# Accumulator of tokens times keys in two banks, key sum in a bank of its own, queries of pairs 1 to 3 placed later

## What was changed

The accumulator of tokens times keys moves from one bank to a half of bank 6 and a half of bank 5, and ScalarE copies each half by its own instruction and signal; `form_kv` goes through the halves in that order. The key sum gets bank 4, so `sum_keys` no longer waits for the copy and is placed ahead of the last tile of the accumulation; `form_mix`, which writes bank 4, now waits for VectorE's product that reads the key sum. On TensorE the queries of pair 1 move from ahead of the accumulation to either side of `form_mix`, those of pair 2 to either side of the first tokens and gate, and those of pair 3 into step 0 of the experts. The query steps of ScalarE and VectorE, the splits of the expert weights (one piece more for GpSimd, one fewer for VectorE) and the load of the output weights move with them.

```diff
--- before.py
+++ after.py
@@ -38,7 +38,7 @@
 
 GROUPS = [slice(0, GC + 2 * C)] + [slice(GC + 2 * g * C, GC + 2 * (g + 1) * C) for g in (1, 2, 3)]
 PIECES = [(0, 0), (1, 0), (0, 1), (1, 1), (0, 2), (1, 2), (0, 3), (1, 3)]
-DVE_PIECES = (0, 1, 2, 3, 4, 5)
+DVE_PIECES = (0, 1, 2, 4, 6)
 
 
 def need(engine, semaphore, count):
@@ -164,12 +164,13 @@
         k_banks = q_banks = banks[0:4]
         expert_banks = banks[0:EXPERT_BANKS]
         p_be = banks[3]
-        turn_banks = banks[4:6]
+        p_wmean = banks[4]
         p_o, p_tq = banks[4], banks[5]
-        p_xk, p_kv = banks[6], banks[7]
+        xk_banks = (banks[6], banks[5])
+        p_kv = banks[7]
         p_tn, p_g = banks[6], banks[7]
         p_bkq, p_bog = banks[6], banks[7]
-        p_ksum = banks[6][:, C:2 * C]
+        p_ksum = banks[4][:, 0:C]
         p_sixth = banks[6][:, 0:C]
         mix_banks = (p_o, p_kv)
         G_EXP = GC + C + 2
@@ -259,8 +260,8 @@
             sp.dma_start(wv_t[:, :, :], wv).then_inc(ld_wv, 16)
             load_experts(0)
             load_experts(1)
+            sp.dma_start(wo_raw[:, :, :], wo).then_inc(ld_wo, 16)
             load_experts(2)
-            sp.dma_start(wo_raw[:, :, :], wo).then_inc(ld_wo, 16)
             load_experts(3)
             for t in range(TILES - 1):
                 sp.wait_ge(y_set, t + 1)
@@ -408,13 +409,13 @@
             add_up_keys(2)
             add_up_keys(3)
             fold_keys()
+            experts_low(3)
+            scale_tokens(0)
             dot_queries(1)
-            scale_tokens(0)
+            experts_low(5)
             scale_queries(1)
-            gp.wait_ge(qz_dve, 1)
-            experts_low(6)
+            scale_tokens(1)
             experts_low(7)
-            scale_tokens(1)
             dot_queries(2)
             for s in range(TILES):
                 step(s)
@@ -432,12 +433,14 @@
                 act.wait_ge(bias_spread, 2)
                 act.activation(b_og[:, :], p_bog[:, 0:C + E + 1], ACT.Copy).then_inc(bias_set, 1)
 
-            def output_weights():
+            def output_weight_means():
                 act.wait_ge(ld_wo, 16)
                 act.wait_ge(const_set, CONSTS)
                 for k in range(K2):
                     act.activation(wo_c[:, k, 0:C], wo_raw[:, k], ACT.Copy, scale=-1.0 / C,
                                    accum_out=wo_c[:, k, C:C + 1]).then_inc(wo_mean, 1)
+
+            def output_weights():
                 for k in range(K2):
                     act.wait_ge(wo_mean, k + 1)
                     act.activation(wo_c[:, k, 0:C], wo_raw[:, k], ACT.Identity, bias=wo_c[:, k, C:C + 1]).then_inc(wo_set, 1)
@@ -478,8 +481,9 @@
                 act.activation(k_sum[:, :], p_ksum, ACT.Copy).then_inc(k_sum_set, 1)
 
             def products_out():
-                act.wait_ge(keys_added, PAIRS)
-                act.activation(xk[:, :], p_xk[:, :], ACT.Copy).then_inc(xk_set, 1)
+                for c in range(K2):
+                    act.wait_ge(keys_added, c + 1)
+                    act.activation(xk[:, c * C:(c + 1) * C], xk_banks[c][:, 0:C], ACT.Copy).then_inc(xk_set, 1)
 
             def mix_out():
                 for d in range(K2):
@@ -572,27 +576,28 @@
             normalise(2)
             keys_exp(2)
             normalise(3)
-            queries_exp(0)
             keys_exp(3)
             experts_high(0)
             experts_high(1)
+            queries_exp(0)
+            output_weight_means()
+            key_sums_out()
+            products_out()
+            output_weights()
             experts_high(2)
             experts_high(3)
-            experts_high(4)
-            queries_exp(1)
-            products_out()
-            key_sums_out()
-            output_weights()
-            experts_high(5)
-            experts_high(6)
             mix_out()
             queries_out(0)
             mix_high()
+            queries_exp(1)
+            experts_high(4)
             token_power(0)
             tokens_high(0)
-            queries_exp(2)
+            experts_high(5)
             token_power(1)
             gate_exp(0)
+            queries_exp(2)
+            experts_high(6)
             experts_high(7)
             queries_exp(3)
             for s in range(TILES):
@@ -607,7 +612,7 @@
             def weights_in(n):
                 dve.wait_ge(w_mean_done, n + 1)
                 for k in range(K2):
-                    dve.tensor_tensor(kq_w[n][:, k], turn_banks[n][:, 0:C], wkq_t[:, n, k], ALU.add).then_inc(w_set_in, 1)
+                    dve.tensor_tensor(kq_w[n][:, k], p_wmean[:, 0:C], wkq_t[:, n, k], ALU.add).then_inc(w_set_in, 1)
 
             def biases_low():
                 dve.wait_ge(be_hi_set, 1)
@@ -780,9 +785,14 @@
 
             def step(s):
                 gate_choice(s)
+                if s == 0:
+                    queries_map(2)
                 add(s, 0, x2[:, s % 4])
                 if s > 0:
                     add(s, 1)
+                if s == 0:
+                    experts_low(6)
+                    queries_in(3)
                 if real(s + 1):
                     tokens_low(s + 1)
                 if s % 2 == 0 and real(s + 2):
@@ -847,34 +857,30 @@
             keys_out(2)
             keys_map(1)
             keys_out(3)
-            queries_in(0)
             keys_map(2)
             keys_map(3)
+            queries_in(0)
             experts_low(0)
-            queries_in(1)
+            experts_low(1)
             queries_map(0)
-            queries_map(1)
-            experts_low(1)
-            experts_low(2)
-            experts_low(3)
             input_means()
             dot_queries(0)
             denominator_sums(0)
+            invert_denominators(0)
             mask_kv()
-            invert_denominators(0)
             scale_queries(0)
-            experts_low(4)
-            denominator_sums(1)
-            queries_in(2)
+            experts_low(2)
+            queries_in(1)
             mix_low()
             residual(0)
-            experts_low(5)
-            invert_denominators(1)
+            queries_map(1)
             tokens_low(0)
-            queries_in(3)
             residual(1)
             gate_logits(0)
-            queries_map(2)
+            queries_in(2)
+            denominator_sums(1)
+            invert_denominators(1)
+            experts_low(4)
             for s in range(TILES - 2):
                 step(s)
             step_before_last()
@@ -905,7 +911,7 @@
 
             def weight_means(n):
                 pe.wait_ge(w_pair_set, n + 1)
-                pe.matmul(turn_banks[n][:, 0:C], cen_n[:, :], w_pair[:, n], start=True, stop=True).then_inc(w_mean_done, 1)
+                pe.matmul(p_wmean[:, 0:C], cen_n[:, :], w_pair[:, n], start=True, stop=True).then_inc(w_mean_done, 1)
 
             def project(t, n, to, signal):
                 p, i = t // 2, t % 2
@@ -928,26 +934,25 @@
                 for t in range(2 * p + at, 2 * p + at + tiles):
                     project(t, 1, q_banks[p], q_projected)
 
-            def add_keys(p):
+            def add_keys(p, parts=(0, 1)):
                 pe.wait_ge(n1_set, 2 * p + 2)
                 pe.wait_ge(k_set, p + 1)
-                for t in (2 * p, 2 * p + 1):
+                for t in [2 * p + i for i in parts]:
                     for c in range(K2):
-                        last = pe.matmul(p_xk[:, c * C:(c + 1) * C], n1[:, t, half(c)], k_o[:, t],
-                                         start=t == 0 and c == 0, stop=t == TILES - 1, skip_group_check=True)
-                last.then_inc(keys_added, 1)
+                        last = pe.matmul(xk_banks[c][:, 0:C], n1[:, t, half(c)], k_o[:, t], start=t == 0, stop=t == TILES - 1)
+                        if t == TILES - 1:
+                            last.then_inc(keys_added, 1)
 
             def sum_keys():
                 pe.wait_ge(k_fold_set, 1)
                 pe.wait_ge(ones_set, 2)
-                pe.wait_ge(xk_set, 1)
                 pe.matmul(p_ksum, ones[:, :], k_fold[:, :], start=True, stop=True).then_inc(ksum_done, 1)
 
             def form_kv():
-                pe.wait_ge(xk_set, 1)
                 pe.wait_ge(ld_wv, 16)
-                for v in range(K2):
-                    for c in range(K2):
+                for c in range(K2):
+                    pe.wait_ge(xk_set, c + 1)
+                    for v in range(K2):
                         pe.matmul(p_kv[:, half(v)], wv_t[:, c, half(v)], xk[:, c * C + v * P:c * C + (v + 1) * P],
                                   start=v == 0 and c == 0, stop=False, skip_group_check=True)
 
@@ -960,6 +965,7 @@
                 last.then_inc(kv_done, 1)
 
             def form_mix():
+                pe.wait_ge(q_dot_dve, 1)
                 pe.wait_ge(kv_set, 1)
                 pe.wait_ge(wo_set, K2)
                 for d, to in enumerate(mix_banks):
@@ -1087,6 +1093,8 @@
 
             def step(s):
                 experts(s, 0)
+                if s == 0:
```

(13 more changed lines are left out.)

## What the kernel has to compute

```python
# 1. linear attention on the channel-normalised input, added to x
Q = elu(heads(conv1x1(ln_c(x), wq, bq))) + 1
K = elu(heads(conv1x1(ln_c(x), wk, bk))) + 1
V = heads(conv1x1(ln_c(x), wv, bv)) / L
KV = einsum('bhld,bhlv->bhdv', K, V)
Z = 1.0 / (einsum('bhld,bhd->bhl', Q, K.sum(axis=-2)) + 1e-6)
x = x + conv1x1(einsum('bhld,bhdv,bhl->bhlv', Q, KV, Z) * L, wo, bo)
# 2. gated experts on the normalised tokens t (L x 256), added to t
g = softmax(n @ W_gate + b_gate); thr = sigmoid(n @ W_thr + b_thr) * 0.25    # n = layernorm(t)
w = where(g >= thr, g - thr, 0); w = w / sum(w)          # 8 experts
t = t + sum_e w[:, e] * (n @ W_exp[e] + b_exp[e])        # W_exp: 8 x 256 x 256
```

## Where the time went without the edit

| what | before |
| --- | --- |
| median of 3 runs | 94.66 us |
| lowest and highest run | 94.59 and 105.93 us |
| span of the profiled execution, slowest core | 92.8 us (all cores 92.4 to 92.8) |
| TensorE busy | 87.6 us, 94% of the span, 470 matmuls |
| VectorE busy | 70.7 us, 76% |
| GpSimd busy | 57.2 us, 62% |
| ScalarE busy | 44.4 us, 48% |
| granted TensorE clock | full speed in all 40 slices |
| chain that ended last | 94% TensorE |

### One profiled run, no edit

One profiled execution on the slowest core, in us unless ns is written; L12 is line 12 of the kernel. 1 busy time (PEld: TensorE's weight loads), 2 busy tenths in 40 slices (PEclk: granted clock), 3 DMA queues, 4 the chain that ended last, 5 costly groups with the idle time before them and its releaser, 6 DMA issues.

```text
span 92.8 us, 1694 instructions; the slowest of 8 cores (92.4 to 92.8 us)
## 1 busy us (share of the span) xinstructions
PE 87.6 (94%) x470; PEld 74.7 (80%) x470; DVE 70.7 (76%) x231; ACT 44.4 (48%) x130; POOL 57.2 (62%) x117
## 2 busy tenths in 40 slices
PE   5999999999789999999999999999999999999950
PEld 5758868888588788899898889889889889788840
DVE  1134799869869799889797889785886875988870
ACT  3240749879367845740745173255174155262200
POOL 6405858979131029792579999689928738549600
PEclk9999999999999999999999999999999999999999
DMA  2997998993000000000000100101000001001011
GB/s 24 302 178 230 314 285 229 296 302 146 0 7 4 4 0 0 0 4 0 7 0 0 56 0 0 56 4 62 2 0 31 25 0 56 0 0 56 7 56 60
DMA packets 4093, 6.51 MB, mean 70 GB/s; under 512 B 402, under 2 KB 1523, under 8 KB 4084
## 3 DMA queue, kind: packets, MB, share of 16 engines
q1 hardware_dynamic: 4080, 6.40, 23.7%
q10 hardware_dynamic: 4, 0.00, 0.0%
HBM read 5.36 MB, written 1.05 MB: 69 GB/s over the span
## 4 chain that ended last, share of the span: by engine, by line
PE 94%; DVE 1%; issue 1%; ACT 1%; DVEq 0%
PE bank L887 70%; PE bank L936 8%; PE bank L898 3%; PE bank L1008 2%; PE bank L981 2%; PE bank L904 2%; PE bank L908 2%; PE bank L919 1%; PE bank L1075 1%; PE bank L951 1%; PE bank L966 1%; PE bank L1063 1%; PE bank L944 1%; PE bank L958 1%; ACT xk L482 1%
## 5 line engine op out<-in xcount | busy, mean ns | idle before, releaser
L887 PE MATMUL bank<-we_hi,n_hi 128*128 128x512 f32 (+2 forms) x82 | 22.7, 358 | 0.0
L887 PE MATMUL bank<-we_hi,n_lo 128*128 128x512 f32 (+2 forms) x82 | 21.8, 347 | 0.0
L887 PE MATMUL bank<-we_lo,n_hi 128*128 128x512 f32 (+2 forms) x82 | 21.6, 345 | 0.0
L887 PEld LDWEIGHTS bank<-we_lo,n_hi 128*128 128x128 f32 x82 | 14.2, 189 | 1.9
L887 PEld LDWEIGHTS bank<-we_hi,n_lo 128*128 128x128 f32 x82 | 14.2, 189 | 1.9
L766 DVE SCALAR_TENSOR_TENSOR acc<-bank,w_scale,acc 128x256 f32<-128x256 f32 x28 | 13.5, 482 | 0.9 <-PE bank L887 0.4
L887 PEld LDWEIGHTS bank<-we_hi,n_hi 128*128 128x128 f32 x82 | 13.2, 189 | 1.1
L503 ACT ACTIVATE square<-x 128x256 f32<-128x256 f32 x8 | 3.4, 420 | 13.7 <-DVE x L703 13.7
L372 POOL TENSOR_TENSOR triple<-bias_sum,x_in 128x256 f32<-128x256 f32 x7 | 5.2, 738 | 5.3 <-ACT x_in L541 5.2
L887 PE MATMUL bank<-q_w,x_in 128*128 128x256 f32 x32 | 7.7, 382 | 0.0
L508 ACT ACTIVATE n_hi<-bank 128x256 fp32r<-128x256 f32 x8 | 3.1, 385 | 9.3 <-PE bank L1008 9.3
(11 more groups left out here) (130 smaller groups left out, 193.1 us busy)
## 6 DMA issues: line engine op xcount, KB each, us to landing
we_raw<-in_w_gated SPq DMA_DIRECT2D x3, 512.0 KB, 12.8
x_in<-in_x_cm SPq DMA_DIRECT2D x4, 256.0 KB, 6.5
x_tok<-in_x_tm SPq DMA_DIRECT2D x4, 256.0 KB, 7.6
out_x<-y SPq DMA_DIRECT2D x8, 128.0 KB, 1.9
we_raw<-in_w_gated SPq DMA_DIRECT2D x1, 522.0 KB, 10.9
wkq_t<-in_wk SPq DMA_DIRECT2D x1, 256.0 KB, 3.0
wkq_t<-in_wq SPq DMA_DIRECT2D x1, 256.0 KB, 8.0
wv_t<-in_wv SPq DMA_DIRECT2D x1, 256.0 KB, 8.3
```

Of the source, the lines that this page charges most:

```text
L887: m = pe.matmul(to, a, b, start=first and n == 0, stop=last and n == len(terms) - 1)
```

## A guess before measuring

The prediction took TensorE, busy in 94% of the span, to bound the kernel. Its terms, -0.8 + 0.3 + 0.45 + 0.8 = about +0.7 us, perhaps partly taken up by slack, gave 95.2 us, range 94.0 to 96.6.

## On the chip

The kernel now needs 4.0% more time.

The changed kernel takes 98.23 us in the median against 94.62 us before; the ratio is 1.040, 95% interval 1.036 to 1.045. The forecast was 95.2 us, at most 96.6. At full granted clock the median span of the eight cores went from 92.5 to 95.9 us.

A forecast was written before the change was run, and what follows sets the result against it.

The forecast's parts named there:

- its gap of 0.78 us ahead of the key sum: TensorE between projections and values: key sum waits for the whole accumulator's copy; removing this gains at most 0.8%.
- Nothing is won at the front: From accumulation to values' product: new gaps of 0.3 us and about 0.45 us replace the 0.78 us gap.
- a new wait of 0.3 us for the fold of the keys: At the key sum: accumulation reaches it near 22.4 us, the fold ends at an estimated 22.7 us.
- 0.45 us for the copies: After the key sum: each half accumulator needs a copy, one matmul pair hides the first; about 0.45 us of gap.
- Waits at the third expert product and at the attention of tile 2: Late queries of pairs 2 and 3 delay VectorE and ScalarE: gaps of 0.2 us and 0.6 us.
- The way to be faster: VectorE, given its query work 2 us earlier or later, meets no wait and only the gap goes: 94.0 us.

## Looking back

### Why the forecast of 95.2 us was wrong, and what made the kernel slower

**The main cause.** TensorE projects the queries of pairs 1 to 3 later, so VectorE's and ScalarE's steps on them fall behind the first gate, into the stretch where TensorE already needs those two engines for the first expert products; TensorE, which had run without waiting there, then waits: 1.07 us for VectorE ahead of the third expert product of the first tile and 0.62 us for ScalarE ahead of the attention of tile 2 (the third tile). The measured outcome is 98.23 us against 94.62 us, 4.0% slower (3.6 to 4.5). With the new accumulator alone the kernel was 0.5% faster than before (0.2 to 0.8); with everything but the accumulator the median span of the cores was 98.25 us against 94.7 us, in a single run, and the two waits were as long. Putting the query steps of pair 3 behind the turned queries, with the work of each engine unchanged, brought 99.42 us down to 98.32 us on chips where the kernel before takes 97.0 us; moving pair 2 ahead of the gate as well left a median span of 94.4 us on cores at full clock, against 95.9 us for the change and 92.5 us before. In that variant the rest stands in two places: about 0.9 us ahead of the values' product, where TensorE waits 1.09 us for GpSimd's fold of the keys, and 1.1 us behind it, 0.88 us of them at the third expert product. How much of this belongs to the weight splits, which moved with the queries, was not separated.

**TensorE bounds, and its gap of 0.78 us ahead of the key sum is worth at most 0.8%.** This held: the matmuls are the same 470, only gaps moved, and the accumulator by itself gave 0.5%.

**Nothing is won at the front.** The forecast put a new wait of 0.3 us for the fold of the keys and 0.45 us for the copies against the 0.78 us gap. On core 2 the balance came out right, the values' product starts when it would have, but by luck: the fold cost 0.87 us (0.51 to 1.23 us by core), the copies about 0.3 us, and what this is too much was made up by an accumulation that started at 17.58 us, 0.4 us earlier than forecast. The forecast took GpSimd's lengths as fixed. While VectorE split two pieces of weights, the last two additions of keys took 2.97 us and the fold 1.07 us; with VectorE's splits held back until the fold was done it was 2.69 and 0.73 us.

**Waits at the third expert product and at the attention of tile 2.** This is the step that failed. Both places and the mechanism were forecast: VectorE's and ScalarE's steps for the late queries come in front of what TensorE needs. The wait for the turned queries had the forecast size, 0.62 us against 0.6 us. The wait at the third product was forecast at 0.2 us and is 1.07 us, and 1.1 us of smaller delays, 0.36 us of them inside that attention, were not forecast at all; from the values' product to the end of the first tile's experts 0.8 us of loss became 2.76 us. The forecast charged only pair 3's addition and one weight split (which stand behind the first of the expert sums, not ahead of it), and left out what else had moved between the gate's logits and the third product. VectorE's timeline of core 2, kernel before and then after, shows it:

```profile
36.19 0.22 DVE L728 SCALAR_TENSOR_TENSOR logit<-bank,rstd,b_og 128x9 f32<-128x9 f32 x1
...
36.52 0.68 DVE L660 SCALAR_TENSOR_TENSOR q_o<-q_e,bank 128x512 f32<-128x512 f32 x1
37.12 0.15 DVE L737 TENSOR_SCALAR thr_den<-thr_exp 128x1 f32<-128x1 f32 x1
```

```profile
33.75 0.23 DVE L733 SCALAR_TENSOR_TENSOR logit<-bank,rstd,b_og 128x9 f32<-128x9 f32 x1 [0.26 <-issue]
...
34.56 0.88 DVE L660 SCALAR_TENSOR_TENSOR bank<-bank,rstd,b_kq 128x256 f32<-128x256 f32 x2 [0.39 <-PE bank L893]
35.35 0.68 DVE L680 TENSOR_REDUCE den<-q_dot 128x16 f32<-128x512 f32 x1
...
36.44 0.63 DVE L625 TENSOR_TENSOR we_lo<-we_raw,we_hi 128x512 fp32r<-128x512 f32 x1
36.99 0.14 DVE L742 TENSOR_SCALAR thr_den<-thr_exp 128x1 f32<-128x1 f32 x1
...
38.56 0.68 DVE L665 SCALAR_TENSOR_TENSOR q_o<-q_e,bank 128x512 f32<-128x512 f32 x1
...
39.55 1.16 DVE L625 TENSOR_TENSOR we_lo<-we_raw,we_hi 128x512 fp32r<-128x512 f32 x1
```

From the logits to the gate choice (its first instruction is the one of 0.14 to 0.15 us) it was 0.93 us and is 3.24 us: pair 2's addition (which had to wait for its projection), pair 1's denominators and a weight split stand between. Then pair 2's map and a second split come ahead of the third product, which TensorE was ready for at 39.69 us; the split ends at 40.71 us. That split takes 1.16 us where the one before it took 0.63 us, since GpSimd splits weights at the same time. Before the change this piece was GpSimd's, done at 37.35 us:

```profile
36.04 1.31 POOL L322 TENSOR_TENSOR we_lo<-we_raw,we_hi 128x512 fp32r<-128x512 f32 x1
```

So the wait has two parts that came together, the late queries and a split handed to VectorE, and no run gave the split back to GpSimd. With pair 3's steps behind the turned queries, moving this split ahead of the gate choice as well made the kernel slower, not faster (2.1% above the kernel before instead of 1.2%): the wait was 1.15 us, ended by the map of pair 2's queries, whose bank the third product writes. So the place of that one instruction is not what TensorE waits for at the third product; VectorE is late with either order.

At the attention of tile 2 it is the order of ScalarE's queue, as forecast: the exponential of pair 3 stands in front of the tokens and the turned queries, and ScalarE idled 4.33 us before it. With pair 3's addition and exponential put behind the turned queries, that wait went entirely.

**The way to be faster.** The forecast's counter-case, VectorE meeting no wait, asked for 94.0 us. At full clock it did not happen; the chance of 0.11 for slower by over 2% was too small, as VectorE was busy for 5.4 of 6.0 us between 34 and 40 us before the change and had little room for what was moved there.

**VectorE and GpSimd in each other's way.** The Trainium skill, page "SBUF — State Buffer", section "Who interferes with whom", says that a VectorE instruction with two inputs in SBUF contends with a GpSimd instruction that reads SBUF, that the ports they share are an exclusive lock, and that the order of issue decides who is blocked. The traces here agree: a VectorE subtraction of only 8 columns, started 0.68 us after a GpSimd subtraction, took 0.64 us and ended 0.03 us after it.

### What to carry to other kernels

Work taken from in front of the bounding engine's queue does not vanish: ask which engine prepares its results, and at what time those steps will now reach that engine's queue. Write down that engine's queue instruction by instruction between the two points that the bounding engine waits for; here VectorE's list from the gate's logits to the gate choice was 0.93 us long before and 3.24 us after. In an in-order queue, put an instruction whose input is late behind those whose inputs are ready.

### What the runs showed of the hardware

VectorE and GpSimd hold each other up when both read their operands from SBUF: in the kernel after, the same split of 512 columns took 0.63 us where no GpSimd instruction was running when it started, 1.16 us and 1.78 us where GpSimd had started its own split (1.28 and 1.79 us long) 0.68 and 0.55 us earlier, and in a variant a split of 8 columns took 0.64 us.

The granted TensorE clock changed what the same program costs. At 1.00 throughout, the change is 4.0% slower. Where TensorE, busy without a gap from about 10 us on, was granted 0.82 of the upper level (2.4 GHz) between 12 and 28 us and 1.00 after that, it is 2.6% slower (2.2 to 3.0): the accumulation takes 5.43 instead of 4.48 us there, and the wait of 0.87 us for the fold is gone. With 0.81 from about 10 us to the end, a variant of it with pairs 2 and 3 moved was 0.4% faster than the kernel before (0.2 to 0.7), while on cores at full clock its span is 1.9 us above that of before. At 0.81 its trace shows no wait of TensorE behind the first loads: with a slower TensorE the other engines are not late.
